# Latent attention: two phases become one, with scores computed transposed and values as weights

### What is the reference?

```python
def _L1_xattn_ref(hidden_q, kv_c, Wq, w_kc_q, w_kc_kv, W_qr, W_kr, Wo):
    H, K = 16, 128
    ...
    q_hk = (hidden_q @ Wq.T).reshape(b, s, H, K)
    q_big = jnp.einsum('bshk,hkq->bshq', q_hk, w_kc_q)
    kv_rope = kv_c * cos[None] + _rotate_half(kv_c) * sin[None]     # 4 x 256 x 64
    q_r = jnp.einsum('bshq,hqr->bhsr', q_big, W_qr)
    k_r = jnp.einsum('bld,hdr->bhlr', kv_rope, W_kr)
    scores = jnp.einsum('bhsr,bhlr->bhsl', q_r, k_r)
    attn = jax.nn.softmax(scores, axis=-1)
    ctx_c = jnp.einsum('bhsl,bld->bhsd', attn, kv_rope)
    ctx_lat = jnp.einsum('bhsd,hkd->bshk', ctx_c, w_kc_kv)
    return ctx_lat.reshape(b, s, H * K) @ Wo.T
...
x = x + jnp.tanh(g_xattn[1]) * _L1_xattn_ref(_layernorm(x, axis=-1), ctx_512, ...)
```

### What was edited?

Latent attention becomes one phase over all 1024 tokens: 32 pairs (a batch and two heads, 256 queries) and 16 quads (two pairs). The keys stand twice, in rows 0 to 63 and 64 to 127, so that a head's scores are a product of 64 rows. The scores are computed once with queries in partitions, only for the row maxima, and again transposed, with keys in partitions, where the negated maxima are added by a matmul of 8 rows ahead of the products; ScalarE takes the exponential straight from PSUM. The exponentials are the moving operand of the value products, with 32 columns of the values (or ones) as weights, one head in each of four column tiles. The output projection is added up quad by quad. The rotation of the latent values moves into layer 0's experts, where they stand in `CTN` afterwards. In the experts, `outputs(0)` moves to after the first product of tile `tiles + 1`, and the statistics one tile later. The setup stores `B` in two parts of 32 rows a head.

```diff
-                            pe.matmul(PS[q:q + DC, 6 + o, 0:C], r[:, 704:768], r[:, 768:1024], start=True, stop=True).then_inc(s["ab"], 1)
+                            for p in range(2):
+                                m = pe.matmul(PS[q:q + 32, 6 + o, p * C:p * C + C], r[:, 704 + 32 * p:736 + 32 * p], r[:, 768:1024], start=True, stop=True)
+                            m.then_inc(s["ab"], 1)
...
                                 v.tensor_tensor(A[:, b, :], A[:, b, :], PS[:, 2 + b, :], ALU.mult).then_inc(s["au"], 1)
+                            if n == tiles + 1:
+                                outputs(0)
+                            if glu:
                                 v.wait_ge(s["au"], n + 1)
...
-                            if n == tiles + LAG - 1:
-                                outputs(0)
+                            if n == tiles + LAG:
+                                stats(0)
+                            if layer == 0 and n == tiles + 5:
+                                rope()
...
+        def latent_attention():
+            NP, NQ = B * MH // 2, B * MH // 4
+            SP, SQ = 6, 4
...
+                SC, ST, XY, DEN, OUT, AUX = 0, 2, 4, 5, 6, 7
...
+                        def project(n):
+                            j, m = divmod(n, MH // 2)
+                            h = j // 2
...
+                            for k in range(KC):
+                                i = mm3(pe, PS[:, bank_of(n), 0:S], pair(AH, AL, slice(None), k, slice(m * P, m * P + P)),
+                                        pair(HHS[h], HLS[h], slice(None), k, slice((j % 2) * S, (j % 2) * S + S)), k == 0, k == KC - 1)
+                            i.then_inc(s["qp"], 1)
+                        def scores(n):
+                            j = n // (MH // 2)
+                            pe.wait_ge(s["q_lo"], n + 1)
+                            if n:
+                                pe.wait_ge(s["mxd"], n)
+                            for qt in range(2):
+                                for n3, (left, right) in enumerate(((QH, KBH), (QH, KBL), (QL, KBH))):
+                                    for hh in range(2):
+                                        rows = slice(DC * hh, DC * hh + DC)
+                                        i = pe.matmul(PS[:, SC + hh, qt * S:qt * S + S], left[rows, n % 8, qt * P:qt * P + P],
+                                                      right[rows, j // 2, (j % 2) * S:(j % 2) * S + S], start=n3 == 0, stop=n3 == 2)
+                            i.then_inc(s["sc"], 1)
+                        def maxima(q):
...
+                            for qt in range(2):
+                                i = pe.matmul(PS[:, AUX, qt * P:qt * P + P], MM[:, q % 2, qt, :], identr[:, :], start=True, stop=True)
+                            i.then_inc(s["mt"], 1)
+                        def scores_turned(n):
+                            j, q = n // (MH // 2), n // 2
+                            pe.wait_ge(s["mt_c"], q + 1)
+                            if n:
+                                pe.wait_ge(s["ex"], n)
+                            for hh in range(2):
+                                rows = slice(DC * hh, DC * hh + 8)
+                                pe.matmul(PS[:, ST + hh, :].rearrange("p (k q) -> p k q", k=2), MSEL[rows, 2 * (n % 2) + hh, :],
+                                          MTR[rows, q % 2, :].unsqueeze(1).broadcast_to([8, 2, S]), start=True, stop=False, skip_group_check=True)
+                            for n3, (left, right) in enumerate(((KBH, QH), (KBL, QH), (KBH, QL))):
+                                for kt in range(2):
+                                    for hh in range(2):
+                                        rows = slice(DC * hh, DC * hh + DC)
+                                        k0 = (j % 2) * S + kt * P
+                                        i = pe.matmul(PS[:, ST + hh, kt * S:kt * S + S], left[rows, j // 2, k0:k0 + P], right[rows, n % 8, :],
+                                                      start=False, stop=n3 == 2, skip_group_check=True)
+                            i.then_inc(s["st"], 1)
+                        def values(q):
...
+                            for part in range(3):
+                                o = PS[:, XY, part * S:part * S + S] if part < 2 else PS[:, DEN, 0:S]
+                                for kt in range(2):
+                                    for i in range(4):
+                                        left = CTN[:, 2 * j + kt, 32 * part:32 * part + 32] if part < 2 else ones1[:, 0:32]
+                                        m = pe.matmul(o[32 * i:32 * i + 32, :], left, E[:, (2 * q + i // 2) % 4, i % 2, kt, :],
+                                                      start=kt == 0, stop=kt == 1, skip_group_check=True)
+                            m.then_inc(s["pv"], 1)
+                        def output(q):
...
+                            for qt in range(2):
+                                for part in range(2):
+                                    i = mm3(pe, PS[:, OUT, qt * C:qt * C + C], pair(CH, CL, slice(None), q % 2, part, slice(qt * P, qt * P + P)),
+                                            pair(BH, BL, slice(None), 2 * m + part), m == 0 and part == 0 and qt == 0, m == 3 and part == 1, skip=True)
...
+                        for n in range(NP):
+                            if n % 2 and n + 1 < NP:
+                                maxima((n + 1) // 2)
+                            scores_turned(n)
+                            if n + SQ < NP:
+                                scores(n + SQ)
+                            if n + SP < NP:
+                                project(n + SP)
+                            if n == 0:
+                                transposes(1)
+                            if n % 2 == 0 and n >= 2:
+                                values(n // 2 - 1)
+                            if n % 2 and n >= 5:
+                                output((n - 5) // 2)
+                        values(NQ - 1)
+                        output(NQ - 2)
+                        output(NQ - 1)
...
+                        def exps(n):
+                            act.wait_ge(s["st"], n + 1)
+                            if n >= 4:
+                                act.wait_ge(s["pv"], (n - 4) // 2 + 1)
+                            act.activation(E[:, n % 4].rearrange("p h k q -> p (h k q)"), PS[:, ST:ST + 2, :].rearrange("p a b -> p (a b)"),
+                                           ACT.Exp).then_inc(s["ex"], 1)
...
+                        def query_lo(n):
...
+                            v.tensor_tensor(QL[:, n % 8, :], PS[:, bank_of(n), 0:S], QH[:, n % 8, :].bitcast(F32), ALU.subtract).then_inc(s["q_lo"], 1)
+                        def highest(n):
+                            v.wait_ge(s["sc"], n + 1)
+                            v.tensor_reduce(mx[:, (n // 2) % 2, n % 2].rearrange("p h q -> p (h q)"),
+                                            PS[:, SC:SC + 2, :].rearrange("p a (q k) -> p (a q) k", q=2), AX.X, ALU.max).then_inc(s["mxd"], 1)
...
+                        def context(q):
+                            v.wait_ge(s["pv"], q + 1)
+                            v.reciprocal(rin[:, :], PS[:, DEN, 0:S]).then_inc(s["rec"], 1)
+                            v.wait_ge(s["rec"], q + 1)
...
+                            v.tensor_tensor(CT[:, :, :], PS[:, XY, :].rearrange("p (a q) -> p a q", a=2),
+                                            rin[:, :].unsqueeze(1).broadcast_to([P, 2, S]), ALU.mult).then_inc(s["ctx"], 1)
+                        def context_lo(q):
+                            v.wait_ge(s["c_hi"], q + 1)
+                            v.tensor_tensor(CL[:, q % 2], CT[:, :, :], CH[:, q % 2].bitcast(F32), ALU.subtract).then_inc(s["c_lo"], 1)
...
+                        for n in range(NP):
+                            if n + SQ < NP:
+                                highest(n + SQ)
+                            if n % 2 and (n + 4) // 2 < NQ:
+                                maxima((n + 4) // 2)
+                            if n + SP < NP:
+                                query_lo(n + SP)
+                            if n == 0:
+                                split_lo(1)
+                            if n % 2 and n >= 3:
+                                context((n - 3) // 2)
+                            if n % 2 == 0 and n >= 4:
+                                context_lo((n - 4) // 2)
+                            if n >= 12 and n % 8 == 4:
+                                residual((n - 12) // 8)
```

More of the change, by code:

```diff
@@ L1118, in _ @@
                                             ALU.subtract).then_inc(s["w_lo"], 1)
-                            if layer != 3 and n == tiles + 2:
+                            if layer != 3 and n == tiles + 4:
                                 stats_gpsimd(g, s, 0, 0)
@@ L1450, in latent_attention @@
+                H2H = ph.sb("H2H", [P, KC, TOK], F32R)
+                H2L = ph.sb("H2L", [P, KC, TOK], F32R)
```

(209 more changed lines are left out.)

123 lines of the change are left out of this document (38 added, 85 removed).

### Where does the old version spend its time?

How to read it: one execution, slowest core, us unless ns; L and a number is a source line. 1 busy time by engine, 2 the same in 40 slices (tenths; PEclk the granted TensorE clock), 3 DMA queues, 4 the chain that set the end, 5 groups by cost and what they waited for, 6 DMA issues and landing times. The chain is left out here.

```text
span 1321.4 us, 19209 instructions
## 1 busy us (share of the span) xinstructions
PE 1120.7 (85%) x7082; PEld 949.6 (72%) x7082; DVE 761.4 (58%) x1909; ACT 588.5 (45%) x1015; POOL 245.1 (19%) x265
## 2 busy tenths in 40 slices
PE   5969988689799799899699799973697979879987
PEld 3637777478578587688499589863585867768776
DVE  2357777576475555444576467468545647554544
ACT  3337777446265334343244244331344726434333
POOL 1210000040050233333000000061103103033332
PEclk9999999899899799899899899976698989989999
DMA  9400000000000222231000000010100000022322
GB/s 351 128 2 2 2 1 2 0 1 1 1 0 1 70 84 84 85 97 57 1 1 1 1 1 1 1 38 0 32 1 0 1 1 1 1 89 80 98 84 74
DMA packets 17836, 48.93 MB, mean 37 GB/s; under 512 B 3088, under 2 KB 5264, under 8 KB 17616
## 3 DMA queue, kind: packets, MB, share of 16 engines
q1 hardware_dynamic: 17744, 47.71, 11.2%
HBM read 46.53 MB, written 1.05 MB: 36 GB/s over the span
## 5 line engine op out<-in xcount | busy, mean ns | idle before, releaser
L1117 POOL TENSOR_TENSOR p_WML<-p_raw,p_WMH 128x768 fp32r<-128x768 f32 x62 | 113.9, 1840 | 202.4 <-ACT p_WMH L1219 196.8
L1277 ACT ACTIVATE p_AHI<-p_A 128x512 fp32r<-128x512 f32 x62 | 39.2, 632 | 174.7 <-DVE p_A L1418 174.7
L202 POOL TENSOR_SCALAR rstds<-mvs 128x4 f32<-128x4 f32 x16 | 4.2, 261 | 603.8 <-DVE mvs L197 376.3
L1418 DVE TENSOR_TENSOR p_A<-p_A,PS 128x512 f32<-128x512 f32 x62 | 42.7, 688 | 105.6 <-PE PS L1173 105.3
L890 PE MATMUL PS<-p_V,p_PTS 128*128 128x128 f32 x768 | 95.6, 275 | 0.0
L890 PEld LDWEIGHTS PS<-p_V,p_PTS 128*128 128x128 f32 x768 | 91.0, 193 | 0.0
L952 ACT ACTIVATE p_E<-p_E 128x768 f32<-128x768 f32 x64 | 54.1, 845 | 70.9 <-DVE p_E L1018 70.9
L816 POOL TENSOR_SCALAR p_KMH<-p_QKH,CP 128x256 fp32r<-128x256 f32 x128 | 63.8, 519 | 97.8 <-PE PS L873 52.3
L581 PE MATMUL PS<-p_FT,p_PTS 128*128 128x128 f32 x512 | 66.9, 286 | 16.2 <-DVE XNS L730 15.2
L79 PE MATMUL PS<-p_WMH,p_AHI 128*128 128x256 f32 x248 | 71.0, 286 | 11.1 <-DVE XS L1388 7.8
L581 PEld LDWEIGHTS PS<-p_FT,p_PTS 128*128 128x128 f32 x512 | 62.8, 199 | 22.2 <-DVE p_PTS L766 20.8
(11 more groups left out here) (424 smaller groups left out, 3310.3 us busy)
## 6 DMA issues: line engine op xcount, KB each, us to landing
p_raw<-in_moe SPq DMA_DIRECT2D x62, 448.0 KB, 3.3
p_fr<-in_fold SPq DMA_DIRECT2D x16, 512.0 KB, 3.8
p_raw<-in_wpack SPq DMA_DIRECT2D x8, 416.0 KB, 7.9
CP<-in_consts SPq DMA_DIRECT2D x1, 1725.0 KB, 12.3
XS<-in_x SPq DMA_DIRECT2D x1, 1024.0 KB, 15.2
W2R<-in_ffn SPq DMA_DIRECT2D x4, 256.0 KB, 4.3
p_W3R<-in_ffn SPq DMA_DIRECT2D x4, 256.0 KB, 3.5
out<-XS SPq DMA_DIRECT2D x8, 128.0 KB, 2.5
```

The costliest lines, as they stand in the source:

```text
L1117: g.tensor_tensor(WML[:, n % RING, :], raw[:, n % RAW, 0:SEL], WMH[:, n % RING, 0:SEL].bitcast(F32), ALU.subtract).then_inc(s["w_lo"], 1)
```

### How fast was the old version?

| what | value |
|---|---|
| time, median of 3 | 1324.54 us (1321.85 to 1332.15) |
| the profiled execution, its own time | 1323.46 us |
| its span in the trace | 1321.4 us, mean granted clock 0.933 |
| TensorE matmul busy | 1120.7 us (85%) |
| VectorE busy | 761.4 us (58%) |
| ScalarE busy | 588.5 us (45%) |
| latent attention, both halves | 628 to 866 us of the span |
| TensorE, VectorE, ScalarE busy in it | 204.4, 140.3, 88.0 us |

### Did it help?

Run time went down by 3.5%.

The changed kernel takes 1284.53 us (median of 4 runs, 1272.68 to 1292.78) against 1323.8 us; ratio 0.9652, 95% interval 0.9607 to 0.9697. In a later session, beside other runs of the kernel before, it took 1274.59 us (median of 4) against 1327.9 us, ratio 0.9567 (0.951 to 0.9624). The ratios leave out executions over 1.5% slower than the fastest of their kernel, here those of 1292.78 and 1295.29 us.

The account below looks back on a forecast made before the run. TensorE was taken to bound latent attention: 32 pairs at about 5.1 us make 163, plus 27 gives 190 against 238, 48 saved; with some 5 us from the experts, the kernel was predicted at 1271 us, range 1238 to 1302.

Parts of the forecast that it names:

- a pair of heads costs about 5.1 us if the tiles run side by side: Latent attention: projection, both score sets, values, output and maxima, with some switching, take about 5.1 us; thirty-two make 163 us.
- switching between tile shapes: Latent attention, TensorE: some switching is included in the pair's about 5.1 us, with no separate price stated.
- VectorE, put at 3.2 us a pair: Latent attention: one reduction of 1.22 us plus splits and division, about 3.2 us by estimate, staying below TensorE.
- That tiles overlap: Latent attention: two score products in row tiles and four value products in column tiles run at once, taken from code.
- the way to a slower kernel that the forecast named: Latent tiles not side by side: values 5.3 us a pair, scores 3.3, stage about 350, kernel 1435; slower 0.09.
- One start and end on top of the pairs, 27 us: Latent attention: starts, ends, filling and draining add 27 us, giving 190 against 238, 48 saved.
- Moving the experts' read-out saves some 5 us: Experts, two layers: the 3.9 us wait at the tile where the halves meet mostly goes, some 5 us.
- The added product of the setup hides under transfers: Setup: the extra pass hides under transfers; no time was added for it.

### Why the time came out as predicted, and where the steps were off

The kernel was forecast at 1271 us and took 1284.5, and 1274.6 when it was timed again. **The main cause is the latent stage, 42.5 of the 42.7 us by which the profiled span fell: 237.5 to 195.0 us.** It has two parts. Run as two phases with a barrier between, the new pipeline took 218.7 us: 18.8 us come from what changed inside a phase, 16.9 of them busy time of TensorE, and 23.7 from having one start and one end. The other stretches gain 10.9 us and lose 10.7.

- *TensorE bounds the stage, and a pair of heads costs about 5.1 us if the tiles run side by side.* Measured 5.21, with TensorE busy for 40.00 of 40 us. The values were taken at 1.35 us a pair and took 1.37, half of the 2.73 us of a quad (two pairs); the transposed scores took 1.23 instead of 1.0, the projection 0.81 to 0.90 instead of 0.75. The 0.3 us that the forecast put on top of its terms for switching between tile shapes covers about that. VectorE, put at 3.2 us a pair, took 3.35. That tiles overlap was taken from the code, as no row of the forecast showed it. The trace of the kernel before did show it, in the setup: at 59.35 us two products of 64 columns start together, in columns 0 to 63 and 64 to 127. For the new stage it was shown afterwards: reordering the same value products so that one column tile works at a time took a quad from 2.73 to 7.98 us and the kernel to 1374 us, slower than before the change. So the way to a slower kernel that the forecast named was real, and the order of a loop keeps it shut; by the forecast's own terms, 5.5 us more a pair, its stage would be 366 us and not 350. With one column tile at a time the value products are 7.98 / 2.73 = 2.9 times slower, and that order still overlaps a little. The Trainium skill, "TensorE: Matmul & The Clock Gate", Part 3, says that matmuls in different tiles run concurrently and states 2.38 times the speed for three column tiles. The ratio of 2.9 for four agrees with that.
- *One start and end on top of the pairs, 27 us; the stage 190, 48 saved.* Measured 195.0 - 32 x 5.21 = 28 us, and 42.5 saved: of the 5 us by which the stage is longer, 3.5 stand in the pairs and 1.3 at the start and end.
- *Moving the experts' read-out saves some 5 us.* Undersized. With the read-out put back alone, the two phases took 5.0 and 5.5 us more, 10.5 in all. TensorE's two waits of 3.9 us, which had gone entirely, were back; its idle time was 6.5 us longer in all and its busy time 4.0 us. Why it was busy longer stays open.
- *The added product of the setup hides under transfers.* This step failed, and it was put at nothing without a row. In the setup of the kernel before, TensorE's last wait for a transfer ended at 24.5 us; from there to 65 us it was busy without a break, and the added product had nothing to hide under. Where TensorE kept its slow pace, a head took 4.74 us against 3.32 and 3.75 in turn before, and the setup 102 us against 86.5. 0.85 us a head are the added product. On average the kernel before took 3.53, so 0.36 more are lost. Of these, 0.22 are an overlap that it had in every second head, the two products of 64 columns side by side, and that no head has with products of 32 columns; 0.14 stay unexplained. In other executions TensorE went to its fast pace in the same code and a head took 2.65 us; then the setup took 90 us. With the product left out TensorE stayed at its slow pace, the setup took 90 us too, and the kernels agreed (1276.4 us without the product, 1274.6 with).
- *Unforeseen:* the stretch from the latent stage to the last experts, with no change in its code, took 303.4 us after and 298.0 before in the profiled executions, at a granted clock of 0.84 and 0.86; repeated, the changed kernel took 299.1 there. That is not put down to the change.

So the total came close partly because two misses cancelled: the experts gave 5 us more than forecast, the setup took back 3 to 16.

### What carries over to other kernels?

A stage that runs twice pays its start and end twice: look at what the bounding engine waits for between the halves before counting products, here 23.7 of 42.5 us. Small products side by side in the array are worth much, but by their order in the program: go round the tiles in the inner loop. And when the preparation grows to make that possible, read whether the engine in question is busy there, not whether transfers run somewhere in the same phase, and whether products that ran side by side still do.

### What did the runs show of the hardware?

- Products in different tiles ran at once. A pair of 64-row products in two row tiles was followed by the next after 0.12 us, and so was a single one. With one head's six products put before the other's, products that come later in the program started beside, and before, earlier ones in the other row tile (704.18 and 704.30 us), and the loss was 10 us instead of 46.
- In the setup of the kernel before, a product of 64 columns and the next head's of 64 columns started together (59.35 us) when they lay in different halves of the columns, and the head took 3.32 us instead of 3.75. With products of 32 columns in the place of the first, every head at that pace took the same time (3.89 with one of them, 4.74 with two).
- In the setup the same passes ran at two paces, 1.11 or 0.66 us for four, in the same code and in different executions, with TensorE busy at both. The profile's clock column read 1.00 from 50 to 60 us in the changed kernel at the fast pace, 1.00 in the kernel before and in the run with the row tiles reordered at the slow pace, and 0.50 in the run with two phases, slow as well; there the pace has to be read from the distance between starts.
